# GRU decoder with attention: the state's gate products move behind the state product, and one filler matmul per half goes

### Which function is being tuned?

```python
def step(h, x_t):
    hid = jnp.broadcast_to(h[:, None, :], (Bn, Sn, Hn))
    combined = jnp.concatenate([hid, enc_hiddens], axis=2)
    score = jnp.tanh(jnp.einsum('bsk,kh->bsh', combined, W_att))
    score = jnp.einsum('bsh,h->bs', score, V_att[:, 0])
    attn = jax.nn.softmax(score, axis=-1)
    context = jnp.einsum('bs,bsh->bh', attn, enc_hiddens)
    inp = jnp.concatenate([x_t, context], axis=1)
    gz, gr, gh = jnp.split(inp @ Wi + b, 3, axis=1)
    rz, rr, rh = jnp.split(h @ Uh, 3, axis=1)
    z = jax.nn.sigmoid(gz + rz)
    r = jax.nn.sigmoid(gr + rr)
    hh = jnp.tanh(gh + r * rh)
    h_new = z * h + (1.0 - z) * hh
    return (h_new, h_new)
_, outs = jax.lax.scan(step, last_hidden, jnp.swapaxes(dec_seq, 0, 1))
```

### What does the change do?

`state_terms` leaves the attention part of a half, where it stood between `input_terms` and `previous_state` of the other group, and is called one half later, for the same group and step, at the head of the next half. There it stands behind the state product that ended the half before and ahead of the filler matmuls, of which one is left in place of two.

```diff
                 def half(att, upd, ahead):
 
+                    if upd:
+                        g, t, k = upd
+                        state_terms(g, k)
                     if att and upd:
-                        g, t, k = att
-                        idle(g, 2)
+                        idle(att[0], 1)
                     if upd:
                         g, t, k = upd
                         prob_total(g, k)
...
                         score(g, k, upd[2] if upd else None)
                         idle(g, 0 if upd else 6)
                         input_terms(g, t)
-                        state_terms(g, k)
                     if ahead:
                         g, k = ahead
                         previous_state(g, k)
```

### Where does the old version spend its time?

How to read it: one execution, slowest core, us unless ns; L and a number is a source line. 1 busy time by engine, 2 the same in 40 slices (tenths; PEclk the granted TensorE clock), 3 DMA queues, 4 the chain that set the end, 5 groups by cost and what they waited for, 6 DMA issues and landing times. The chain is left out here.

```text
span 1080.9 us, 61936 instructions
## 1 busy us (share of the span) xinstructions
PE 944.7 (87%) x24871; PEld 774.4 (72%) x24872; DVE 777.4 (72%) x4012; ACT 620.6 (57%) x2240; POOL 245.2 (23%) x728
## 2 busy tenths in 40 slices
PE   5766539999359999999999999999999999999972
PEld 3554415555238888888888888888888888888861
DVE  4888453444367877877878778778778787787767
ACT  4353213333116777777777777777777777777740
POOL 3344163666521111111111111111111111111110
PEclk9698679999769999999999999999999999999985
DMA  9700722111100000000000000000000000000000
GB/s 298 247 1 0 89 105 37 38 35 30 35 20 2 0 0 0 0 0 0 0 0 0 0 0 0 0 0 0 0 0 0 0 0 0 0 0 0 0 2 19
DMA packets 31603, 25.88 MB, mean 24 GB/s; under 512 B 10205, under 2 KB 24426, under 8 KB 31322
## 3 DMA queue, kind: packets, MB, share of 16 engines
q1 hardware_dynamic: 30074, 22.49, 8.1%
q0 software_dynamic: 1504, 3.09, 0.9%
HBM read 19.91 MB, written 5.66 MB: 24 GB/s over the span
## 5 line engine op out<-in xcount | busy, mean ns | idle before, releaser
L1289 PE MATMUL pair<-prob,enc_gate 128*128 128x24 bf16 x9216 | 272.0, 183 | 0.0
L1289 PEld LDWEIGHTS pair<-prob,enc_gate 128*128 128x128 bf16 x9216 | 250.6, 96 | 0.8
L1240 POOL TENSOR_TENSOR hall<-state,halves 128x4 f32 (+1 forms) x256 | 51.8, 202 | 636.3 <-DVE state L1437 636.3
L1353 ACT ACTIVATE bent<-enc_pre,hp 128x128 f32<-128x128 f32 x512 | 177.7, 394 | 8.4
L1377 DVE TENSOR_TENSOR prob<-prob 128x16 f32<-128x16 f32 x512 | 89.6, 175 | 88.0 <-ACT prob L1369 79.2
L1314 PE MATMUL pair<-enc_gate,ident_bf 128*128 128x384 bf16 x526 | 126.6, 323 | 0.0
L1307 PEld LDWEIGHTS pair<-V_rows,bent 128*32 128x32 f32 x8192 | 120.9, 111 | 0.0
L1369 ACT ACTIVATE prob<-pair,neg_max 128x16 f32<-128x16 f32 x256 | 70.3, 275 | 79.3 <-DVE neg_max L1433 79.3
L1307 PE MATMUL pair<-V_rows,bent 128*32 128x1 f32 x8192 | 115.6, 171 | 0.0
L1403 DVE TENSOR_TENSOR args<-enc_pre,hp 128x256 f32<-128x256 f32 x256 | 108.9, 425 | 4.8 <-ACT hp L1350 0.4
L1298 PE MATMUL pair<-bent,V_rows 128*32 128x128 f32 x2048 | 109.0, 285 | 1.1
(11 more groups left out here) (245 smaller groups left out, 1617.3 us busy)
## 6 DMA issues: line engine op xcount, KB each, us to landing
W_sb<-in_L_ffn_W_dram SPq DMA_DIRECT2D x8, 1024.0 KB, 9.3
rows<-slots_in SPq DMA_DIRECT2D x31, 64.5 KB, 1.8
slots_in<-zeros SPq DMA_DIRECT2D x1, 1984.0 KB, 20.2
moe_g<-in_L_ffn_gamma_dram SPq DMA_DIRECT2D x1, 1024.0 KB, 19.8
moe_b<-in_L_ffn_beta_dram SPq DMA_DIRECT2D x1, 1024.0 KB, 12.9
gathered<-y_tok SPq DMA_DIRECT2D x8, 128.0 KB, 2.6
resid<-in_x_dram SPq DMA_DIRECT2D x1, 512.0 KB, 4.2
ctx_tok<-in_ctx_dram SPq DMA_DIRECT2D x1, 512.0 KB, 5.5
```

What stands on the lines that cost most here:

```text
L1289: last = e.matmul(gate_copies(c, g), enc_gate[:, g * CHUNKS + q, i, at:at + H], parts.broadcast_to([P, COPIES, PARTS, GB]), start=False, s ...
L1353: e.activation(bent[:, g, j, :], enc_pre[:, g * GB + j, :], ACT.Tanh, bias=hp[:, g, j:j + 1])
```

### What were the times without the change?

| what | value |
|---|---|
| time, median of 3 runs | 1084.0 us (1083.69 to 1085.1) |
| the profiled execution: time, span | 1082.67 us, 1080.9 us |
| TensorE (PE) busy | 944.7 us, 87% of the span |
| its weight loads (PEld) busy | 774.4 us, 72% |
| VectorE (DVE), ScalarE (ACT), GpSimd (POOL) busy | 777.4, 620.6, 245.2 us |
| 600 to 700 us, inside the decoder: PE, PEld, DVE, ACT busy | 99.85, 87.50, 79.73, 71.60 us |
| granted TensorE clock there | 1.00 |

### Faster or slower?

The kernel needs nearly the same time, 0.3% less.

| | before | after |
|---|---|---|
| time, median of 15 runs each | 1084.93 us | 1082.23 us |
| ratio to before (95% interval) | | 0.997 (0.9961 to 0.9978) |
| profiled execution: time, span | 1082.67, 1080.9 us | 1082.08, 1080.3 us |

A forecast was written before the change was run, and what follows sets the result against it. Each half was taken as bound by a ring through TensorE's queue, stopped 0.09 us by the tanh; 0.06 us of that gained over 256 halves, about 15 us, gave 1069 us, range 1058 to 1084.

The forecast's parts named there:

- The scores stood still for the tanh: TensorE's queue ahead of the score matmuls: stop of 0.09 us a half, the state product standing behind nine matmuls (0.28 us).
- The queue reaches the total: TensorE's load for the total: after state product, nine moved matmuls and one filler, forecast at 704.64, as late as before.
- the three chains: Rings bounding each half: forecast to come out nearly equal, with some of the gain going to whichever is late.
- 0.06 us a half: Gain counted per half out of the 0.09 us stop ahead of the scores; over 256 halves about 15 us.
- The strongest way to a slower time: State product waits for the state, delaying the total; 0.03 us a half more, no tanh gain: about 1092 us; slower: 0.15.

### Why was the forecast right in direction and more than five times too large?

The change moves nine matmuls from ahead of the state product to behind it and drops one filler matmul. A half is one stretch of TensorE's work: the gates of one group of sequences, the scores of the other, and at its end the state product. The program's loop holds four halves to a pass, and its turn is the branch from one pass to the next. The main cause of the small gain: the turn, which stood in slack before, now stands on the chain that sets the end. Three of every four halves went from 2.80 us (the mean of the three) to 2.73, as counted; the fourth, in which TensorE's queue goes through the loop's branch, went from 2.83 to 2.98 us. Of 0.20 us gained per pass 0.05 is left, 3 us over 63 passes; measured were 2.7 us (1084.93 to 1082.23).

Point by point:

- *The scores stood still for the tanh, 0.09 us a half, because the state product came late behind the nine matmuls.* This held. The state product's load now follows the end of the state by 0.05 us in place of 0.18, and in an ordinary half the scores follow the gates at once. The idle time ahead of the scores fell from 17.6 to 7.6 us in the stretch from 450 to 1000 us. The 0.09 was a mean over unlike halves: 0.10 to 0.12 us in the three ordinary ones and 0.04 at the turn, and 0.04 us a half stays even where the tanh is ready early.
- *The queue reaches the total (the matmul that sums the probabilities) as late as before, and the three chains, by the tanh, by the probabilities and by the queue's own order, come out nearly equal.* This held in ordinary halves: 0.69 us from the load of the state product to that of the total, where the forecast had 0.67. The total still comes 0.05 us after the probabilities, as before, and the queue reaches it at nearly the same time, so it has no slack left. With the second filler put back the halves grew by 0.16 us, about the filler's length, and the kernel took 1122.65 us.
- *0.06 us a half, "over 256 halves about 15 us".* This step failed: it took one half for all. The halves repeat in fours, and the turn between two passes was left out of the sum. At it the next load comes 0.46 us after the state product's, not 0.14, and the gates start 0.23 us later. Before the change the gates at the turn were late by only 0.10 us, and that was hidden: the gates' loads ended 0.02 us after the tanh, for which the scores had to wait in any case.
- *The strongest way to a slower time: the state product really waits for the state, and everything behind it delays the total.* The mechanism was the right one to name. It came true, but at the turn alone, and there with 0.24 us in place of the 0.03 us a half that had been put on it.

That the turn is the cause is shown by four runs. With eight halves to a pass, so 31 turns in place of 63, the changed kernel took 1073.91 us; with 126 turns, 1095.34 us; and the long half was found at the turn each time, 2.97 us against 2.73. The old order with 31 turns took 1086.15 us, no less than with 63 (1086.22). With the change undone in TensorE's half at the turn alone the kernel took 1071.85 us, 1.3% less than the kernel before, though the loop turns as often: nearly the whole forecast gain was there to be had in three halves of four.

The dropped filler is no rival. With it dropped and the nine matmuls left in place the kernel took 1083.76 us, 2.3 us less than before, but its halves still took 2.78 to 2.82 us; only with the matmuls moved do they take 2.73. The move alone, both fillers kept, cost 36.6 us. The ordinary halves need both parts.

The Trainium skill (Perfetto Trace Analysis, Sequencer Loop) says that a control instruction is run by the sequencer itself, while an engine's instruction is pushed into a queue. The trace agrees: the turn's addition, branch and set-up have records on the sequencer, of 0.03, 0.21 and 0.05 us, between two loads of TensorE. The Trainium skill (Advanced Engine Details and Errata, Control Flow Timing) puts a compare-and-branch at about 108 ns. The trace differs: its record lasts 0.21 us at a turn, in the kernel before (215 ns) and after (208 ns), and only the last one, which leaves the loop, 83 and 76 ns; the measurement decides.

So the branch itself did not become longer; it came later. Before the change the turn's addition started 0.10 us ahead of the state product's load, and the branch together with it. After the change the addition starts with that load, which waits for the state, and the branch 0.10 us behind it. From this load to the next the turn takes 0.46 us in place of 0.33, and of the 0.32 us more than in an ordinary half 0.24 reach the gates.

What stays open is how much of the 0.24 us is due to the wait ahead of the branch and how much to the slack that is gone behind it. The turn with a wait and without slack, and the turn without a wait and with slack, were measured; the two other pairs were not.

### What carries over to other kernels?

A half taken from the middle of a trace is not the loop: lay the starts of one instruction over a whole pass, with its turn, before multiplying by the count. When a change makes an engine's queue wait right ahead of the loop's branch, or takes away the filler behind it, price the branch as work on the chain. It can be thinned out by a longer body (about 8 us here), or the order at the turn can be left as it was (about 10 us).

### What did the runs show of the hardware?

In the straight-line halves behind the loop, the old order too takes 2.73 us a half: the last six of the kernel before with eight halves to a pass took 2.73 us each, while those in its loop took 2.79 to 2.83. The difference shows in the three input matmuls, whose addresses in the loop come from registers, set by an instruction ahead of each. The timeline of that kernel, first in the loop, then behind it:

```profile
702.80 0.31 PEld L1263 LDWEIGHTS pair<-x_gate,ident_bf 128*128 128x128 bf16 x3
...
703.02 0.23 PEld L1272 LDWEIGHTS pair<-state,Uh_parts 128*128 128x128 bf16 x6
```

```profile
1036.86 0.14 PEld L1263 LDWEIGHTS pair<-x_gate,ident_bf 128*128 128x128 bf16 x3
...
1036.93 0.23 PEld L1272 LDWEIGHTS pair<-state,Uh_parts 128*128 128x128 bf16 x6
...
1037.24 0.30 PEld L1256 LDWEIGHTS pair<-state,Wh_neg 128*128 128x128 f32 x2
```

0.22 us in the loop, 0.07 behind it. Behind the loop the state product's load came at 1037.24, 0.05 us after the state was ready at 1037.19, with the nine matmuls still ahead of it. So both the register work (0.15 us) and the matmuls (0.28 us) made the state product late, where the forecast had put it down to the matmuls only; with either gone, it comes as soon as the state is there. This was seen in the trace and not tried inside the loop, and behind it the other engines have no register work either, so that it is the register work alone is not shown.
